# State product first in each chunk, and one input projection earlier in the scan stage of a conv, attention and expert kernel

**Profiler page.** How to read it: one execution, slowest core, us unless ns; L and a number is a source line. 1 busy time by engine, 2 the same in 40 slices (tenths; PEclk the granted TensorE clock), 3 DMA queues, 4 the chain that set the end, 5 groups by cost and what they waited for, 6 DMA issues and landing times. The chain is left out here.

```text
span 2320.5 us, 39728 instructions
## 1 busy us (share of the span) xinstructions
PE 2112.2 (91%) x11827; PEld 1716.7 (74%) x11827; DVE 1650.2 (71%) x4246; ACT 1296.8 (56%) x2669; POOL 1528.0 (66%) x1444
## 2 busy tenths in 40 slices
PE   4699999999968999999999999999999992899993
PEld 2466666676747888888888888888888881788883
DVE  4778888888556777877887778777887762344444
ACT  3667676676414666666666666666666660233331
POOL 2678778888524666686785867868768675355551
PEclk9889899989878999999999999999999995899995
DMA  1950000000000010010010100101001000555545
GB/s 44 387 216 10 10 10 1 10 1 1 19 19 10 2 26 1 4 42 1 11 35 1 41 5 7 39 2 28 18 3 44 2 25 30 189 195 194 193 163 218
DMA packets 135401, 130.93 MB, mean 56 GB/s; under 512 B 82885, under 2 KB 101359, under 8 KB 135190
## 3 DMA queue, kind: packets, MB, share of 16 engines
q1 hardware_dynamic: 124950, 107.12, 15.1%
q0 software_dynamic: 9088, 17.07, 2.2%
q10 hardware_dynamic: 1152, 4.19, 0.4%
HBM read 64.78 MB, written 65.10 MB: 56 GB/s over the span
## 5 line engine op out<-in xcount | busy, mean ns | idle before, releaser
L1277 POOL TENSOR_TENSOR plo<-pf,phi 128x512 fp32r<-128x512 f32 (+1 forms) x640 | 751.9, 1186 | 339.4 <-ACT phi L1505 303.9
L1503 ACT ACTIVATE pf<-psum 128x512 f32<-128x512 f32 (+1 forms) x640 | 357.2, 558 | 412.7 <-PE psum L1338 307.4
L1505 ACT ACTIVATE phi<-psum 128x512 fp32r<-128x512 f32 (+1 forms) x640 | 355.0, 555 | 0.0
L1649 DVE CUSTOM_DVE_ANT_0 psum<-psum,ahead_wide 128x128 f32<-128x128 f32 (+3 forms) x512 | 247.0, 503 | 69.2 <-PE psum L1391 64.9
L1336 PE MATMUL psum<-phi,x_tok 128*128 128x512 f32 (+1 forms) x640 | 265.8, 415 | 5.6 <-POOL plo L1277 5.6
L1930 POOL DMA_INDIRECT chosen<-yg,xg x156 | 152.8, 979 | 153.5 <-DVE yg L2042 114.2
L1391 PE MATMUL psum<-xT,qT 128*128 128x512 f32 (+3 forms) x768 | 244.6, 346 | 4.9 <-DVE peak L1649 3.3
L1336 PE MATMUL psum<-qT,xT 128*128 128x512 f32 (+1 forms) x640 | 237.9, 372 | 2.1 <-ACT phi L1505 1.3
L1338 PE MATMUL psum<-phi,x_tok 128*128 128x512 f32 (+1 forms) x640 | 237.7, 371 | 0.0
L1337 PE MATMUL psum<-plo,x_tok 128*128 128x512 f32 (+1 forms) x640 | 237.6, 371 | 0.0
L1337 PE MATMUL psum<-qT,xT 128*128 128x512 f32 (+1 forms) x640 | 236.6, 370 | 0.0
(11 more groups left out here) (304 smaller groups left out, 5221.9 us busy)
## 6 DMA issues: line engine op xcount, KB each, us to landing
wg<-turned_w SPq DMA_DIRECT2D x39, 874.0 KB
routed<-empty SPq DMA_DIRECT2D x1, 34056.0 KB, 95.8
xg<-routed SPq DMA_DIRECT2D x39, 264.0 KB
qT<-nmax SPq DMA_DIRECT2D x512, 0.5 KB, 2.0
y<-chosen SPq DMA_DIRECT2D x8, 1024.0 KB, 10.3
turned_w<-wT SPq DMA_DIRECT2D x8, 874.0 KB, 4.5
x_in_sb<-in_x SPq DMA_DIRECT2D x8, 512.0 KB, 3.4
out<-o_st ACTq DMA_DIRECT2D x8, 512.0 KB, 5.8
```

What stands on the lines that cost most here:

```text
L1277: g_.tensor_tensor(plo[:, T % RP, 0:n], pf[:, T % RF, 0:n], phi[:, T % RP, 0:n].bitcast(F32), ALU.subtract).then_inc(a["low_ready"], 1)
L1503: s_.activation(pf[:, T % RF, 0:n], bank[T % RS][:, 0:n], ACT.Exp)
L1505: s_.activation(phi[:, T % RP, 0:n], bank[T % RS][:, 0:n], ACT.Exp).then_inc(a["high_ready"], 1)
L1649: last = v.tensor_tensor_reduce(out=source[:, col:col + n], in0=source[:, col:col + n], in1=ahead_wide[:, HALF - n:HALF], scale=1.0, scala ...
```

**Starting point.**

| | before |
|---|---|
| median of 3 runs | 2322.28 us (2321.93 to 2326.09) |
| profiled execution, its own time | 2322.28 us, span 2320.5 us |
| mean granted TensorE clock | 0.94 |
| busy in the whole span | PE 2112.2 us (91%), DVE 1650.2 (71%), ACT 1296.8 (56%), POOL 1528.0 (66%) |
| state products L547 | 101.0 to 660.0 us of the span |
| 116 to 580 us, PE busy | 437.3 of 464 us (94%) |
| 116 to 580 us, DVE busy | 403.6 of 464 us (87%) |

**Computes.**

```python
zxbcdt = jnp.einsum('bchw,dc->bdhw', layernorm(x), in_proj_w)
z, xBC, dt = split(zxbcdt)              # 256, 320, 8 channels
xBC = silu(depthwise_conv3x3(xBC) + conv_b)
dt = softplus(dt + dt_bias)
...
Acs = jnp.cumsum(Ac, axis=-1)
Ldec = jnp.where(tri, jnp.exp(Acs[..., :, None] - Acs[..., None, :]), 0.0)
Y_diag = jnp.einsum('bcqhn,bcshn,bhcqs,bcshp->bcqhp', Cc, Bc, Ldec, Xc)
decay_states = jnp.exp(Acs[..., -1:] - Acs)
states = jnp.einsum('bcqhn,bhcq,bcqhp->bchpn', Bc, decay_states, Xc)
...
Y_off = jnp.einsum('bcqhn,bchpn,bhcq->bcqhp', Cc, prev, jnp.exp(Acs))
y = Y_diag + Y_off + D * xs
y = rmsnorm(y * silu(z))
x = x + y @ out_proj_w.T
```

**Patch.** In `chunk_y` of PE the state product (L547) with its three waits (for `Xd`, for S of the chunk before, and for what was last drained from bank 5) is moved from behind the products of `Ldec` to the head of the function. `project(n, 2)`, an input projection of 128 x 512 into `spare`, is issued in the step j = 0 behind `chunk_seg` and ahead of `chunk_turn` and `project_dt`, where it was behind `project_dt`. No instruction is added or taken away.

```diff
--- before.py
+++ after.py
@@ -530,6 +530,13 @@
                     def chunk_y(g):
                         n, c = g // NC, g % NC
                         sl = slice(c * P, (c + 1) * P)
+                        pe.wait_ge(s["xd_ready"], g + 1)
+                        need(pe, "state_ready", g)
+                        if small_drained[0]:
+                            pe.wait_ge(s[small_drained[0]], small_drained[1])
+                        states[0] = g + 1
+                        t.matmul(bank[5][0:NS, 0:DI], tok[:, g % 3, DI:DI + NS], Xd[:, g % 2, :], start=True, stop=True
+                                 ).then_inc(s["st_ready"], 1)
                         need(pe, "y_drained", g)
                         pe.wait_ge(s["gl_ready"], g + 1)
                         pe.wait_ge(s["tok_copied"], g + 1)
@@ -539,13 +546,6 @@
                                 t.matmul(bank[4][:, DI + m * P:DI + (m + 1) * P], xsC[:, n % 2, m, sl], skip_w[:, m, :], start=True, stop=False)
                             last = t.matmul(bank[4][:, DI + h * HD:DI + (h + 1) * HD], Ldec[:, g % 2, h, :],
                                             tok[:, g % 3, h * HD:(h + 1) * HD], start=False, stop=(h % 4 == 3))
-                        pe.wait_ge(s["xd_ready"], g + 1)
-                        need(pe, "state_ready", g)
-                        if small_drained[0]:
-                            pe.wait_ge(s[small_drained[0]], small_drained[1])
-                        states[0] = g + 1
-                        t.matmul(bank[5][0:NS, 0:DI], tok[:, g % 3, DI:DI + NS], Xd[:, g % 2, :], start=True, stop=True
-                                 ).then_inc(s["st_ready"], 1)
                         if c:
                             last = t.matmul(bank[4][:, 0:DI], BC[:, n % 2, 1, sl], S[:, g % 2, :], start=True, stop=True)
                         last.then_inc(s["y_ready"], 1)
@@ -558,6 +558,8 @@
                             chunk_in(step)
                             chunk_seg(step)
                         if has(n):
+                            if j == 0:
+                                project(n, 2)
                             if j == 1:
                                 project(n, 4)
                             if j == 7:
@@ -573,7 +575,6 @@
                             if j == 0:
                                 project_dt(n)
                                 small = ("dtabs_ready", n + 1)
-                                project(n, 2)
                             if j == 3:
                                 cumulate(n)
                                 small = ("nacs_ready", n + 1)
```

**Estimate beforehand.** The prediction saw the change acting only in the scan stage, where PE and DVE hold each other in turn. It summed 2322.3 + 3 (longer waits) - 1 (early projection) to about 2324.5 us, range 2317 to 2331.

**Effect.** Run time went up by 0.70%.

| | before | after |
|---|---|---|
| median of 6 runs | 2322.11 us (2320.82 to 2326.09) | 2340.14 us (2334.17 to 2347.49) |
| ratio, 95% interval | | 1.0070 (1.0050 to 1.0091) |
| profiled execution, span | 2320.5 us | 2340.0 us |
| mean granted TensorE clock | 0.94 | 0.934 |
| last `Xd` of POOL starts at | 652.7 us | 672.3 us |

The kernel is slower by 0.7%, outside the range that was given. In the two traces the first `Xd` starts at 90.1 us and the last one 19.6 us later than before, and the span has grown by 19.5 us: all of the loss lies in the scan stage.

What follows compares the result with a forecast made beforehand.

Steps and rivals of the forecast that it cites:

- the state product at the head would wait longer: Ahead of chunk_y on PE: waits grow by 6 us, about half lost again in DVE's slack, so +3 us.
- The wait for the small work on bank 5: Ahead of chunk_y: PE's wait for DVE's small work moves up in two steps of eight, counted as another 1 us.
- S, 0.40 us behind y: Ahead of chunk_y: DVE writes S 0.40 us behind y, so each of 13 waits grows about 0.4 us, 5 us together.
- the change adds and removes no instruction: Whole change, acting only in the scan stage: no instruction added or removed; the sum has no term for it.
- the early projection gains 1 us by filling a gap of PE: Before the transposes: project(n, 2) fills the gap where PE waits for the gated y, -1 us by estimate.
- The slack of ACT: ACT's copies move up by 1 to 2 us in eight steps, but ACT isn't the limit, so no gain counted.
- DVE would take back half of what PE waits longer: Scan stage: DVE has slack before its next wait for PE, so about half of the 6 us is lost again.

**Why the prediction was wrong.**

The prediction said 2324.5 us (2317 to 2331) and the kernel took 2340.14 us, 0.70% (0.50 to 0.91%) above before.

**The main cause is the granted clock of TensorE in the steps that begin an image.** In those steps PE does 16 passes of 8 columns for dt (1.85 us) and, somewhat later, `chunk_y` with its products of 32 columns. Before, the projection of 512 columns (1.1 us) stood between them; the change took it out and put it ahead of the transposes. In the trace after, PE was busy all through these steps, and its granted clock still fell to 1.2 GHz behind the narrow products, in five of six steps. The six took 70.1 us instead of 57.7, 12.3 of the 19.6 us that the scan stage lost (the eight images have eight such steps, six of them whole inside the stage). Over eight traces the clock fell in 16 of 18 steps with this order, and in 1 of 30 with wide products in between. With the projection moved alone the kernel took 0.51% longer. With the projection and the dt products only swapped in place, so that nothing ran earlier than the transposes, it took 0.39% longer. And with the projection early but four unused products of 128 columns put where it had been, the loss was gone (0.9989 of before, 0.9974 to 1.0004), although PE had more to do.

**The second cause is the order of the products in `chunk_y`.** The state product moved alone cost 0.43% (0.19 to 0.67%); its waits moved alone, the product left in place, 0.12% (-0.01 to 0.25%). In the middle of the products of `Ldec`, with hardly a wait left, it cost 0.33%. At the full clock and without any wait, PE needed 4.56 us instead of 4.36 us from the start of the projection ahead of `chunk_y` to that of the product behind it. So some 7 us (0.43% less 0.12%) come from tearing the two products of unusual form apart when nothing else is changed; in the trace of the whole change about 4 us of PE's busy time are left for it once the clock is taken off. The trace shows that at a change of form the weight load starts with the product and isn't hidden ahead of it (0.002 us ahead at the median, against 0.109 us into the same form), which costs about 0.1 us each time. No run changes the form alone.

The steps of the prediction, one by one:

- That the state product at the head would wait longer, worth 3 us: the size was right, as the waits alone measured 2.8 us. What PE waited for was judged too simply. The wait for the small work on bank 5, counted with 1 us from a step where it cost nothing, came in another step, 5 times with 3.3 us. The prediction looked at S, 0.40 us behind y, and took `Xd` to be ready; after the change, PE waited for `Xd` 8 times from 116 to 580 us, 13.2 us in all. As those waits took the place of the one for y, PE's idle time in the stage grew only by 3.4 us.
- That the change adds and removes no instruction: true, but the sum drew from it a term of nothing for PE's own time, without a reason, and this is the step that failed. The same products kept PE busy for 16.2 us longer, about 12 us of it by the lower clock and about 4 us by the order in `chunk_y`. The sum priced waits alone.
- That the early projection gains 1 us by filling a gap of PE: failed, with the wrong sign. In the six steps where it moves PE had no gap before either (57.71 us busy of 57.71), and moved alone it costs about 12 us (0.51%). The slack of ACT was read rightly (its copy came earlier and held up nothing), but the projection's worth lay in where it had stood in PE's own stream.
- That DVE would take back half of what PE waits longer: this is part of the 3 us that came out, which may be luck, as no run tests it by itself. The two parts of the change cost 0.43% and 0.51% alone and 0.70% together; their intervals allow for a plain sum as well as for some overlap.

The Trainium skill, "TensorE: Matmul & The Clock Gate", section What's actually happening, says that the clock is set by how busy PE has been of late, and is 1.2 or 2.4 GHz. The two levels are in the trace: four products of 128 columns take 0.71 or 1.22 us. The profile's busy share doesn't tell the steps apart: it was 100% in those that lost the clock, as in those that kept it; what differed was which products PE ran one behind the other before it fell.

**What to carry to other kernels.**

Where the granted clock of a stage is below 1.00, the order of products on TensorE has a price of its own: before moving a wide product, look at what narrow ones will then stand side by side. Compare the granted clock and the length of single steps of the same kind, since here the busy share and the waits showed nothing of it. One trace is not enough for the sum over a stage, as the low-clock time differed by 24 us between two kernels with the same order; the same step over all images and kernels is. Products that use the array in another form than their neighbours (fewer rows or columns of weights) were cheaper here when they stood together. And a product put first for the sake of a consumer should have a consumer that can use it earlier, and here DVE waited for the last product of `chunk_y` either way.

**What was not expected of the hardware.**

- The clock fell with PE busy without a gap: in the 32-column products of `chunk_y` or just behind them, when 1.85 us of passes of 8 columns had come directly ahead, in 16 of 18 steps with that order (6 of 6, 5 of 6 and 5 of 6 in three kernels); with a product of 512 columns, or four of 128, in between, the step ran at 0.95 to 1.00 in 29 of 30 (five kernels) and at 0.89 in one.
- Added work made a kernel faster: 1.0051 of before without the four unused products in each such step, 0.9989 with them.
- One more change between products of form 128\*128 and of form 128\*32 or 32\*128 in a chunk went with 0.2 us more of PE time at the full clock, though the products themselves are the same; at such a change the weight load started with the product and not 0.109 us ahead.
